# Attention scores in two query halves: 64x64 tiles of TensorE in place of 64x128 tiles

## The chip, the cores and the metric

The kernel runs on one NeuronCore of a Trainium2 chip. The metric is the device time of one execution in microseconds (us), as the median of three runs. Five engines work side by side and meet only at semaphores: TensorE (PE; its weight loads are listed apart as PEld), VectorE (DVE), ScalarE (ACT), GpSimd (POOL), and SyncE (SP), which issues the transfers.

## The reference, cut to what matters

The program computes two layers of a model on 4096 tokens. The longest stage, and the one that is changed, is a window attention with 8 heads of 64 channels, followed by a feed-forward, done twice (two layers). A query at position i of its block of 128 sees the keys of its own block up to itself and the keys of the block before from the same position on:

```
sim  = einsum('bhwid,bhwjd->bhwij', bq, bk)        # 128 queries x 256 keys
mask = (i < j) | (i > j + WINDOW) | (j == -1)      # WINDOW = 128
sim  = where(mask, -max, sim)
attn = softmax(sim);  out = einsum('bhwij,bhwjd->bhwid', attn, bv)
```

Counted inside the 256 keys (the block before and the own block), query i can see keys i to i + 128. Queries 0 to 63 thus see nothing beyond key 191, and queries 64 to 127 nothing before key 64: 192 keys for each half.

## The kernel before, in words

Four stages follow each other: tables and token statistics, a long convolution with its gate, the windows (`stage_windows`, from about 416 to 1715 us of the 1974), and a recurrence at the end. Only the windows are touched.

The stage of windows takes 16 turns, 8 chunks of 512 tokens for each of two layers. Each engine has its own instruction list, written out by hand in the order in which it runs (the functions below `@block.tensor`, `@block.vector`, `@block.scalar`, `@block.gpsimd`); an engine never overtakes itself, it waits on semaphores where it needs another's result. A turn has three parts on PE: the attention of chunk n (`attend`), its output projection with the queries, keys and values of chunk n+1, and the feed-forward of chunk n (`feed_forward`).

The attention of a chunk is cut into 16 units u: a block w of 128 queries with a pair of heads p. Two units form a step d, so there are eight score blocks per turn. The names that the prediction uses:

- S(d), the score block (`scores`, L1390 to L1401, matmuls on L1400). Units 2d and 2d+1, two heads each: four fp32 products of 128 queries (weights, 64 channels by 128 queries) with 256 keys (moving). Each fp32 product is two matmul records in the profile. The two heads of a pair lie on SBUF partitions 0 to 63 and 64 to 127, that is on two row tiles of the array, and go to two different PSUM banks. S(0) and S(1) of the next chunk are issued inside the feed-forward of this one (`first_scores`); S(2) to S(7) inside `attend`.
- mask(u) on DVE (L1683): adds the mask and finds the top, per head, from the PSUM bank.
- softmax(u) on ACT (L1863): the exponential with its sum, per head.
- inv(u) on DVE (L1691), and norm(u) on POOL (L1963): the reciprocal of the sums and the scaling of the probabilities.
- T(u) on PE (L1417): four transposes of 128x128. It waits for norm(u) and for the copy of T(u-2).
- copy(u) (L1697 on DVE for even units, L1870 on ACT for odd ones), and W(u) on PE (L1433): probabilities times values, in two column tiles of 64.

PE's own order inside `attend` is T(0), then for d = 2 to 7: S(d), T(2d-3), T(2d-2), W(2d-5), W(2d-4), and at the end T(13) to T(15) and W(11) to W(15) among the value products of the next chunk. DVE's order for each unit is mask(u), inv(u-1), and at u = 11 (and every fourth) `split_output` (L1702) behind inv(u-1). ACT's is softmax(u) and then copy(u-3) where that is odd, with `copy_output` (L1874) every fourth unit.

S(d) waits for the masks of step d-2, since the scores have two pairs of banks.

Of the kernel before, what the change touches and what calls it, by code (L numbers as in the profile page):

```python
# [23 lines left out]
P = 128  # L24
# [13 lines left out]
INNER = HEADS * HEAD  # L38
WINDOW = 128
QK_SCALE = 8.0  # L40
FF = 682
FFT = -(-FF // P)
FF_LAST = FF - (FFT - 1) * P

GATE_WEIGHTS = KT * HID + HID + HIDT * DIM
PIECES = 2 * CHUNKS
LAYER_WEIGHTS = -(-(KT * 3 * INNER + PAIRS * DIM + KT * 2 * FF + FFT * DIM) // PIECES) * PIECES
GATE_PIECE = GATE_WEIGHTS // PIECES
# [50 lines left out]
def dss_and_windows_and_decay(nc, a, out):  # L99
    ctx = ExitStack()  # L100
    with ctx:
        def sem(name):
            return ctx.enter_context(nc.semaphore(name))

        def keep(name, shape, dt=F32):
            return ctx.enter_context(nc.sbuf_tensor(name, shape, dt))

        m = {}

        for engine in ("sp", "dve", "act", "pool"):  # L110
            m[engine + "_turn"] = sem(engine + "_turn")
        m["ps"] = ctx.enter_context(nc.psum_tensor("banks", [P, 8, 512], F32))
        m["XT"] = keep("XT", [P, KT, TOKENS])
        m["ident"] = keep("ident", [P, P])

        m["layer_parts"] = keep("layer_parts", [P, 2, LAYER_WEIGHTS], BF16)
        m["gate_branch"] = nc.dram_tensor("gate_branch", [P, KT, TOKENS], F32).ap()
        m["next_layer"] = nc.dram_tensor("next_layer", [P, 2, LAYER_WEIGHTS], BF16).ap()
        with ExitStack() as stage:
            def sb(name, shape, dt=F32):  # L120
                m[name] = stage.enter_context(nc.sbuf_tensor(name, shape, dt))

            sb("ACC", [P, KT, TOKENS])
            sb("U", [P, TILES, P])
            sb("gate_parts", [P, 2, GATE_WEIGHTS], BF16)
            sb("Wdin", [P, KT, P])
            sb("cols", [P, 16])
            sb("n2", [P, 2, P])
            sb("Cr", [P, P])
            sb("Ci", [P, P])  # L130
            sb("S", [P, 2, 2 * P])
            sb("nPi", [P, P])
            sb("E", [P, 2, P])
            m["lags"] = nc.dram_tensor("lags", [P, 2 * P], F32).ap()
            m["Y1"] = nc.dram_tensor("Y1", [P, TOKENS], F32).ap()
            sb("hankel", [P, LAG_SLOTS, LAG_GROUP, P])
            m["lags_in"] = [sem(f"lags_in{s}") for s in range(2)]
            stage_tables_and_tokens(nc, a, m, sem)
            stage_lags_and_mix(nc, a, m, sem)
        stage_windows(nc, a, m, sem)  # L140
        stage_decay(nc, a, m, sem, out)
# [948 lines left out]
def stage_windows(nc, a, m, sem):  # L1090
# [14 lines left out]
    with ExitStack() as ctx:  # L1105
        def sb(name, shape, dt=F32):
            return ctx.enter_context(nc.sbuf_tensor(name, shape, dt))
# [4 lines left out]
        ps, XT = m["ps"], m["XT"]  # L1112
        parts = m["layer_parts"]
        to_wo = KT * 3 * INNER
        to_w1 = to_wo + PAIRS * DIM
        to_w2 = to_w1 + KT * 2 * FF
        wqkv = parts[:, :, 0:to_wo].rearrange("p r (k n) -> p r k n", k=KT)
# [17 lines left out]
        q_hat = sb("q_hat", [P, PAIRS, CHUNK])  # L1135
        kT = sb("kT", [P, PAIRS, WINDOW + CHUNK])
# [104 lines left out]
        def now(eng, signal, turn, k=None):  # L1241
            eng.wait_ge(signal.sem, signal.at(turn, k))
# [9 lines left out]
        def slots(g):  # L1252

            return slice(2 * (g % 2), 2 * (g % 2) + 2)
# [5 lines left out]
        def rk_banks(g):  # L1260

            return slice(0, 2) if g in (0, 3) else slice(6, 8)

        def score_bank(d, e):

            return 2 * ((d + 1) % 2) + e
# [73 lines left out]
        def _(pe):  # L1340
            mm, turn_over = nc.tensor.matmul, nc.tensor.transpose
# [50 lines left out]
            def scores(n, d):  # L1392

                if d >= EARLY // 2:
                    now(pe, s_masked, n, 4 * (d - EARLY // 2) + 4)
                for i in range(2):
                    w, p = divmod(2 * d + i, PAIRS)
                    for e in range(2):
                        rows = slice(e * HEAD, (e + 1) * HEAD)
                        last = mm(ps[:, score_bank(d, e), i * 2 * WINDOW:(i + 1) * 2 * WINDOW], q_hat[rows, p, w * P:(w + 1) * P],  # L1400
                                  kT[rows, p, w * P:w * P + 2 * WINDOW], start=True, stop=True)  # L1401
                last.then_inc(s_done.sem, 1)

            def first_scores(n, d):
                now(pe, unit_ready, n, 2 * d + 2)
                now(pe, carried, n)
                scores(n, d)

            def attend(n, next_made):
# [35 lines left out]
                for d in range(EARLY // 2, UNITS // 2 + 2):  # L1445
                    if d < UNITS // 2:
                        scores(n, d)
                    both(turn_probs, 2 * d - 3)
                    both(weigh_values, 2 * d - 5)
                    if next_made is not None and d >= UNITS // 2:  # L1450
                        now(pe, s_masked, n)
                        values(next_made, d - UNITS // 2)
# [22 lines left out]
            def feed_forward(n, layer, next_made):  # L1475
                now(pe, normed_ready, n)
                pe.wait_ge(ffn_in.sem, layer)
                for j in range(FFT):
# [3 lines left out]
                    elif next_made is not None:  # L1482
# [3 lines left out]
                        else:  # L1486
                            now(pe, rk_ready, next_made, 3)
                    for bank, first, done in ((2 + j % 2, FF, g_done), (4 + j % 2, 0, a_done)):
                        if j < 2 and bank >= 4 and next_made is not None:
# [87 lines left out]
        def _(dve):  # L1577
# [48 lines left out]
            def scale_unit(n, g):  # L1626
# [4 lines left out]
                if g % 2 == 0:  # L1631
                    v.scalar_tensor_tensor(q_hat[:, first:first + 2, :], ps[:, rk_banks(g), :], QK_SCALE * INV_NORM_MAX,
                                           with_cos[:, slots(g), :], ALU.min, ALU.mult).then_inc(unit_ready.sem, 1)
# [809 lines left out]
def constants():  # L2443
# [15 lines left out]
    for base_row in range(0, P, HEAD):  # L2459
        pairs[base_row:base_row + HEAD, 0, base_row:base_row + HEAD] = 1.0 / QK_SCALE**2  # L2460
        pairs[base_row:base_row + HEAD, 1, base_row:base_row + HEAD] = 1.0
# [12 lines left out]
def laid_out(x):  # L2474

    def tiles(v, n):
        padded = np.concatenate([v, np.zeros(n * P - v.shape[0], v.dtype)])
        return padded.reshape(n, P).T

    def layer(n):  # L2480
        both = lambda v: np.concatenate([v, v])[:, None]
        return np.concatenate([
            both(x["L0_ffn_q_scale"][n]), both(x["L0_ffn_k_scale"][n]), tiles(x["L0_ffn_ln_g"][n], KT),
            tiles(x["L0_ffn_ln_b"][n], KT), tiles(x["L0_ffn_b1"][n][:FF], FFT), tiles(x["L0_ffn_b1"][n][FF:], FFT),
            tiles(x["L0_ffn_b2"][n], KT)], axis=1)
# [40 lines left out]
```

## Time and profile before

| | |
|---|---|
| median of 3 runs | 1976.26 us (1974.76 to 1976.51) |
| the profiled execution | 1975.7 us, span of its instructions 1973.9 us |
| PE busy | 1778.2 us, 90% of the span |
| DVE, ACT, POOL busy | 1272.4 us (64%), 1120.8 us (57%), 588.2 us (30%) |
| L1400, the scores, busy on PE | 147.5 us, 1024 matmul records |
| L1417, the transposes | 154.9 us |
| L1433, probabilities times values | 143.4 us |

Busy time of a line is the union of its records, which overlap, so 1024 records of 408 ns cover 147.5 us and not 418. In a row of the timeline the first number is the start and the second the time until the group's last record ends. The time that a block costs PE is the distance from its start to the start of the next block; its last results land some 0.07 us after that.

### The profile page before, as it was taken

The numbers are of one execution on the slowest core, as the hardware profiler recorded it, in microseconds if no ns is written. First come the engines' busy times: TensorE is split into PE (matmuls) and PEld (weight loads), VectorE is DVE, ScalarE is ACT, GpSimd is POOL, SyncE is SP. The second block draws the span as 40 slices with busy tenths as digits, with TensorE's granted clock in tenths as the row PEclk, the third lists the DMA queues.
The fourth block names the chain that finished last, engine by engine and source line by source line (L and its number), as shares of the span: only waits on it lengthen the run. The fifth ranks groups of instructions, "written<-read, shape, count | busy, mean of one in ns | idle before, by whom it ended". The sixth has DMA issues, their size and how long they took to land. (4 is left out here: it accounts for less than half of the span.)

```text
span 1973.9 us, 33161 instructions
## 1 busy us (share of the span) xinstructions
PE 1778.2 (90%) x10296; PEld 930.0 (47%) x10296; DVE 1272.4 (64%) x2786; ACT 1120.8 (57%) x2430; POOL 588.2 (30%) x799
## 2 busy tenths in 40 slices
PE   3589999769999999999999999999999998668886
PEld 3444444344545545445454454554545545225555
DVE  7654554276585765857658577585675865238987
ACT  4733434455566655666656665666566655237774
POOL 1536757221322413314133141231422413100000
PEclk9889999879999999999999999999999999778998
DMA  3643132311121120211303212021120110211100
GB/s 102 180 124 98 49 97 67 92 44 44 22 64 28 35 50 14 64 41 23 95 17 103 45 22 64 15 49 43 21 64 21 43 43 1 68 43 54 64 22 33
DMA packets 74621, 106.76 MB, mean 54 GB/s; under 512 B 8512, under 2 KB 50240, under 8 KB 74304
## 3 DMA queue, kind: packets, MB, share of 16 engines
q1 hardware_dynamic: 74560, 106.01, 20.9%
q8 instruction: 30, 0.49, 0.1%
q14 instruction: 31, 0.25, 0.0%
HBM read 57.53 MB, written 14.90 MB: 37 GB/s over the span
## 5 line engine op out<-in xcount | busy, mean ns | idle before, releaser
L1863 ACT ACTIVATE norm_work<-masked,neg_top 128x256 f32<-128x256 f32 x512 | 254.5, 499 | 150.6 <-DVE neg_top L1683 82.5
L1963 POOL TENSOR_SCALAR norm_work<-norm_work,inv_sums 128x256 f32<-128x256 f32 x512 | 248.9, 499 | 275.8 <-DVE inv_sums L1691 275.8
L1972 POOL TENSOR_TENSOR wide<-hidden,wide 128x512 bf16<-128x512 f32 x96 | 126.1, 1320 | 580.5 <-ACT wide L1901 580.5
L1683 DVE CUSTOM_DVE_ANT_0 masked<-banks,mask 128x256 f32<-128x256 f32 x496 | 187.6, 418 | 55.0 <-PE banks L1400 54.6
L94 PE MATMUL banks<-oT,layer_parts 128*128 128x512 bf16 (+1 forms) x512 | 195.5, 382 | 6.3 <-DVE oT L1743 4.6
L95 PE MATMUL banks<-oT,layer_parts 128*128 128x512 bf16 (+1 forms) x512 | 194.7, 380 | 0.0
L96 PE MATMUL banks<-oT,layer_parts 128*128 128x512 bf16 (+1 forms) x512 | 194.6, 380 | 0.0
L1417 PE MATMUL banks<-ident,norm_work 128*128 128x128 f32 x1024 | 154.9, 283 | 25.2 <-ACT wide L1870 14.7
L1400 PE MATMUL banks<-kT,q_hat 64*128 64x256 f32 x1024 | 147.5, 408 | 6.2 <-DVE kT L1635 6.2
L1417 PEld LDWEIGHTS banks<-ident,norm_work 128*128 128x128 f32 x1024 | 109.5, 141 | 82.5 <-POOL norm_work L1963 45.2
L1433 PE MATMUL banks<-wide,V 128*64 128x128 f32 x2048 | 143.4, 280 | 0.0
L1611 DVE TENSOR_TENSOR with_cos<-raw,rope 128x1024 f32<-128x1024 f32 x64 | 92.5, 1446 | 47.4 <-ACT raw L1833 47.4
L1433 PEld LDWEIGHTS banks<-wide,V 128*64 128x64 f32 x2048 | 108.9, 136 | 27.8 <-issue 25.1
L1400 PEld LDWEIGHTS banks<-kT,q_hat 64*128 64x128 f32 x1024 | 89.8, 189 | 43.3 <-issue 21.1
L1070 POOL TENSOR_TENSOR hankel<-hg,hankel 128x512 bf16<-128x512 f32 x64 | 77.1, 1205 | 95.2 <-ACT hankel L1002 95.2
L1909 ACT ACTIVATE ge<-banks,ff_cols 128x512 f32<-128x512 f32 x96 | 64.3, 686 | 71.3 <-PE banks L96 71.1
L1697 DVE COPY wide<-banks 128x512 f32<-128x512 f32 x128 | 87.9, 686 | 19.5 <-PE banks L1433 18.0
L1617 DVE TENSOR_TENSOR halves_swapped<-halves_swapped,rope 128x1024 f32<-128x1024 f32 x64 | 82.6, 1291 | 22.8 <-DMA halves_swapped<-raw 22.8
L96 PE MATMUL banks<-shifted,layer_parts 128*128 128x512 bf16 x256 | 97.3, 380 | 0.0
L94 PE MATMUL banks<-shifted,layer_parts 128*128 128x512 bf16 x256 | 97.2, 380 | 0.0
L94 PEld LDWEIGHTS banks<-oT,layer_parts 128*128 128x128 bf16 (+1 forms) x512 | 50.2, 98 | 99.4 <-issue 31.5
L95 PE MATMUL banks<-shifted,layer_parts 128*128 128x512 bf16 x256 | 97.1, 379 | 0.0
(324 smaller groups left out, 3674.1 us busy)
## 6 DMA issues: line engine op xcount, KB each, us to landing
halves_swapped<-raw SPq DMA_DIRECT2D x256, 128.0 KB, 2.3
rope<-in_rope SPq DMA_DIRECT2D x64, 256.0 KB, 4.9
late<-in_weights SPq DMA_DIRECT2D x16, 523.0 KB, 5.2
next_layer<-late SPq DMA_DIRECT2D x16, 261.5 KB, 3.7
tk_x<-in_x SPq DMA_DIRECT2D x8, 512.0 KB, 4.1
layer_parts<-lags SPq DMA_DIRECT2D x8, 512.0 KB, 7.8
gate_branch<-ACC SPq DMA_DIRECT2D x8, 512.0 KB, 3.2
x_rows<-in_x SPq DMA_DIRECT2D x8, 512.0 KB, 4.0
```

What stands on the lines that cost most here:

```text
L94: nc.tensor.matmul(out, w(HI), x(HI), start=start, stop=False)
L95: nc.tensor.matmul(out, w(LO), x(HI), start=False, stop=False)
L96: return nc.tensor.matmul(out, w(HI), x(LO), start=False, stop=stop)
L1400: last = mm(ps[:, score_bank(d, e), i * 2 * WINDOW:(i + 1) * 2 * WINDOW], q_hat[rows, p, w * P:(w + 1) * P], kT[rows, p, w * P:w * P + 2 * ...
L1417: last = turn_over(ps[:, 4 + u % 2, at:at + P], probs[:, u % (DEEP + 1), e, b * P:(b + 1) * P], m["ident"][:, :])
L1433: last = mm(ps[e * HEAD:(e + 1) * HEAD, 6 + w % 2, p * P:(p + 1) * P], V[:, w + b, h * HEAD:(h + 1) * HEAD], probsT[:, u % DEEP, e, b, :], ...
L1611: v.tensor_tensor(with_cos[:, slots(g), :], raw[:, slots(g), :], table(2 * (g % 2)), ALU.mult)\
L1683: v.tensor_tensor_reduce(masked(u, e), ps[:, bank, at:at + 2 * WINDOW], mask_first[:, :] if first and w == 0 else mask[:, :], 1.0, -MASKED ...
L1697: v.tensor_copy(probsT_flat[:, u % DEEP, :], ps[:, 4 + u % 2, :]).then_inc(pt_even.sem, 1)
L1863: f(probs[:, u % (DEEP + 1), e, :], masked(u, e), ACT.Exp, scale=-1.0, bias=neg_top[:, u % DEEP, e:e + 1], accum_out=sums[:, w, h:h + 1]). ...
L1963: g.tensor_scalar(probs[:, u % (DEEP + 1), e, :], probs[:, u % (DEEP + 1), e, :], inv_sums[:, w, 2 * p + e:2 * p + e + 1], 1.0, ALU.mult, ...
L1972: g.tensor_tensor(hh[0:rows, LO, j, :], hidden[0:rows, j % 2, :], hh[0:rows, HI, j, :], ALU.subtract)\
```

## The change

`scores` issues each product as two: queries 0 to 63 of the block with keys 0 to 191, and queries 64 to 127 with keys 64 to 255. The weights of a product are 64 channels by 64 queries, the moving operand is 64 channels by 192 keys, and the output goes to PSUM partitions 0 to 63 or 64 to 127 of the bank. With two heads and two halves the four products of a unit lie on the four 64x64 tiles of the array. The PSUM columns that are not written (64 of 256 in each half) keep what stood there; the mask covers them. On PE each score block also begins with an increment of a semaphore of its own, `pe_turn`, which nobody waits for, as the other engines' lists have it at such places; what the block waits for is waited for there.

```diff
-        for engine in ("sp", "dve", "act", "pool"):
+        for engine in ("sp", "pe", "dve", "act", "pool"):
             m[engine + "_turn"] = sem(engine + "_turn")
...
                 if d >= EARLY // 2:
                     now(pe, s_masked, n, 4 * (d - EARLY // 2) + 4)
+                pe.sem_inc(m["pe_turn"], 1)
                 for i in range(2):
                     w, p = divmod(2 * d + i, PAIRS)
                     for e in range(2):
                         rows = slice(e * HEAD, (e + 1) * HEAD)
-                        last = mm(ps[:, score_bank(d, e), i * 2 * WINDOW:(i + 1) * 2 * WINDOW], q_hat[rows, p, w * P:(w + 1) * P],
-                                  kT[rows, p, w * P:w * P + 2 * WINDOW], start=True, stop=True)
+                        for half in range(2):
+                            queries = slice(half * HALF, (half + 1) * HALF)
+                            keys = slice(half * HALF, half * HALF + SEEN)
+                            last = mm(ps[queries, score_bank(d, e), i * 2 * WINDOW + keys.start:i * 2 * WINDOW + keys.stop],
+                                      q_hat[rows, p, w * P + queries.start:w * P + queries.stop],
+                                      kT[rows, p, w * P + keys.start:w * P + keys.stop], start=True, stop=True)
                 last.then_inc(s_done.sem, 1)
```

HALF is 64 and SEEN is 192. No instruction of DVE, ACT, POOL or SP changes, and no wait is added or taken away. On PE, at the start of a turn's attention, this stood in a row: T(0), S(2), T(1).

```order
L1417 MATMUL banks<-ident,norm_work 128x128 [waits wn_p_normed]
L1417 MATMUL banks<-ident,norm_work 128x128 x3
L1242 REGISTER_ALU
L1400 MATMUL banks<-kT,q_hat 128x256 [waits wn_s_masked]
L1400 MATMUL banks<-kT,q_hat 128x256 x3
L1417 MATMUL banks<-ident,norm_work 128x128 [waits wn_p_normed]
```

At the same place of the changed kernel (its lines lie 2 to 7 further down, so L1424 is the transposes' L1417):

```order
L1424 MATMUL banks<-ident,norm_work 128x128 [waits wn_p_normed]
L1424 MATMUL banks<-ident,norm_work 128x128 x3
L1244 REGISTER_ALU
L1406 MATMUL banks<-kT,q_hat 64x192 [waits wn_s_masked]
L1406 MATMUL banks<-kT,q_hat 64x192 x7
L1424 MATMUL banks<-ident,norm_work 128x128 [waits wn_p_normed]
```

Only the score block differs: eight products of 64x192 in place of four of 128x256, in the same place and behind the same wait. (Instructions that only touch a semaphore are not listed in such rows.)

## Rows read from the trace of the kernel before

**Rows 1.** The page, costliest groups: the score matmuls.
```profile
L1400 PE MATMUL banks<-kT,q_hat 64*128 64x256 f32 x1024 | 147.5, 408 | 6.2 <-DVE kT L1635 6.2
```

**Rows 2.** Busy time of each engine in one whole turn (columns: stretch, engines, clock).
```profile
584.00:665.15 81.15, 79.70 (x502) 40.19 (x501) 55.21 (x129) 50.22 (x119) 24.50 (x40) 1.00 0.18 39
```

**Rows 3.** Timeline of PE, feed-forward with S(0) (start, duration, what).
```profile
577.42 1.14 PE L1400 MATMUL banks<-kT,q_hat 64*128 64x256 f32 x8
578.48 1.90 PE L1516 MATMUL banks<-wide,layer_parts 128*128 128x512 bf16 x8
```

**Rows 4.** Timeline of PE, the attention behind it ([idle before <-releaser]).
```profile
586.91 1.13 PE L1400 MATMUL banks<-kT,q_hat 64*128 64x256 f32 x8
...
589.58 1.13 PE L1400 MATMUL banks<-kT,q_hat 64*128 64x256 f32 x8
590.88 0.63 PE L1417 MATMUL banks<-ident,norm_work 128*128 128x128 f32 x4 [0.16 <-ACT wide L1870]
591.73 0.65 PE L1417 MATMUL banks<-ident,norm_work 128*128 128x128 f32 x4 [0.21 <-POOL norm_work L1963]
...
593.33 1.13 PE L1400 MATMUL banks<-kT,q_hat 64*128 64x256 f32 x8
594.40 1.09 PE L1417 MATMUL banks<-ident,norm_work 128*128 128x128 f32 x8
...
596.44 1.14 PE L1400 MATMUL banks<-kT,q_hat 64*128 64x256 f32 x8
597.51 1.29 PE L1417 MATMUL banks<-ident,norm_work 128*128 128x128 f32 x8
...
599.75 1.14 PE L1400 MATMUL banks<-kT,q_hat 64*128 64x256 f32 x8
600.81 1.28 PE L1417 MATMUL banks<-ident,norm_work 128*128 128x128 f32 x8
602.02 1.09 PE L1433 MATMUL banks<-wide,V 128*64 128x128 f32 x16
603.05 1.13 PE L1400 MATMUL banks<-kT,q_hat 64*128 64x256 f32 x8
...
607.02 0.63 PE L1417 MATMUL banks<-ident,norm_work 128*128 128x128 f32 x4 [0.79 <-ACT wide L1870]
607.87 0.65 PE L1417 MATMUL banks<-ident,norm_work 128*128 128x128 f32 x4 [0.23 <-POOL norm_work L1963]
```

**Rows 5.** Timeline of PE in slices of 0.1 us inside S(6).
```profile
600.07 0.60 PE L1400 MATMUL banks<-kT,q_hat 64*128 64x256 f32 x4
...
600.50 0.38 PE L1400 MATMUL banks<-kT,q_hat 64*128 64x256 f32 x2
```

**Rows 6.** The same near 602.35, inside W: matmuls and weight loads.
```profile
602.02 0.55 PE L1433 MATMUL banks<-wide,V 128*64 128x128 f32 x6
602.18 0.25 PEld L1433 LDWEIGHTS banks<-wide,V 128*64 128x64 f32 x4
```

**Rows 7.** One line, L809 (duration min/median/max, first and last start).
```profile
L809 PE MATMUL banks<-layer_parts,U x128: 272/273/309, 103.8 to 107.4; 128*32 128x128 f32 x128
```

**Rows 8.** Timelines of DVE, ACT and POOL behind S(5).
```profile
596.59 0.57 ACT L1870 ACTIVATE wide<-banks 128x512 f32<-128x512 f32 x1
...
598.70 0.51 ACT L1863 ACTIVATE norm_work<-masked,neg_top 128x256 f32<-128x256 f32 x1
...
597.81 0.42 DVE L1683 CUSTOM_DVE_ANT_0 masked<-banks,mask 128x256 f32<-128x256 f32 x1 [0.22 <-PE banks L1400]
...
598.74 0.67 DVE L1702 TENSOR_TENSOR oT<-banks,oT 128x512 bf16<-128x512 f32 x1
599.33 0.41 DVE L1683 CUSTOM_DVE_ANT_0 masked<-banks,mask 128x256 f32<-128x256 f32 x1
...
600.01 0.16 DVE L1691 RECIPROCAL inv_sums<-sums 128x2 f32<-128x2 f32 x1
...
600.38 0.94 POOL L1963 TENSOR_SCALAR norm_work<-norm_work,inv_sums 128x256 f32<-128x256 f32 x2 [0.41 <-DVE inv_sums L1691]
```

## What was predicted before the changed kernel ran

> **What bounds the kernel now.** I read four views in this order. The page's costliest groups show the scores as 1024 matmul records that cover 147.5 us of PE [rows 1]. That is 128 score blocks (16 turns of 8) of 8 records each, so 1.15 us a block. The busy times by stretch then say which engine such a turn hangs on: in a turn of 81.15 us PE is busy 79.70, DVE 55.21, ACT 50.22, POOL 24.50, at the full clock of 2.4 GHz [rows 2]. So PE sets the length of a turn, with 1.45 us of idle time in it. PE's own timeline shows where that idle time is: all of it inside the attention. In the feed-forward S(0) goes from 577.42 to the next block's start at 578.48, without a gap [rows 3]. In the attention T(3) and T(4) start late by 0.16 and 0.21 us, the blocks of T(7), T(8) and of T(9), T(10) take 1.29 and 1.28 us where one that waits for nothing takes 1.09, and T(13) and T(14) start late by 0.79 and 0.23 us [rows 4]. The reader should see from this that a PE saving counts in full where PE never waits, and that in the attention a chain through DVE, ACT and POOL is just as long as PE's own work. The timelines of these three show the chain [rows 8].
>
> **What one score block costs, before and after.** S(6) starts at 599.75, the next block at 600.81: 1.06 us [rows 4]. Inside it the records start in rounds of two, at 599.75, 600.07 and, two rounds later, at 600.50 [rows 4, 5]. A round is (600.50 - 600.07)/2 = 0.215 us; the first takes 0.32, which is 0.105 more, the load of the first 128 weight columns that nothing hides; and behind the last round (600.50 to 600.81) there is 0.31, one round and 0.095 for the change to another tile shape. So 0.105 + 4 x 0.215 + 0.095 = 1.06. A round moves 256 columns, two tiles side by side.
>
> The new block has 16 records of 192 columns with four tiles, so again four rounds if all four tiles run at once. A round is then 0.215 x 192/256 = 0.161 us. The first weights have 64 columns. W has such weights: 1.03 us from 602.02 to 603.05 for 8 rounds of two records, of 128 columns each, so of 0.215/2 = 0.108 us, leaves 0.17, which is 0.095 for the shape and 0.075 before; half of 0.105, 0.053, is the other reading, and I take 0.055 [rows 4]. The new block is 0.055 + 4 x 0.161 + 0.095 = 0.79 us. It saves 0.27 us, and its results are complete 0.27 us earlier too.
>
> That four tiles run at once is what the trace of before doesn't show. It shows two row tiles at once (the rounds of S), two column tiles at once (W: 16 records in 8 rounds), and four column tiles of 32 at once: L809 has 128 records from 103.8 to 107.4 us, 28 ns each, where one alone would stream for 108 ns [rows 4, 5, 7]. The bounds of the new block are therefore 0.79 (four at once) and, if only two run at once, eight rounds: 0.055 + 8 x 0.161 + 0.095 = 1.44 us. I take the lower end, since each half of the arrangement stands in a row and the two heads write to different banks as before. The new rounds ask for a record every 40 ns; L809 got one every 28, so issuing doesn't limit them.
>
> The new increment of `pe_turn` costs PE's sequencer an instruction per block. What it waits for (the masks of step d-2) is several us old when it comes, S(6) waiting for masks of units 8 and 9 that were made behind S(4) of 593.33. Queued behind it are S(d) itself and all of PE. The sequencer works ahead of the array, so I cost it at nothing. If it did hold the array until the block before had drained, it would add about 0.07 us (the overhang of each block: S(6) runs 1.14, next start 1.06) and a start-up. No row shows such an instruction on PE; I bound it by 0 and 0.2 us per block, the upper end being 0.22, the time from a score block's end to the first mask on DVE, which passes such an increment [rows 8]. I take 0, and keep the other end as a rival.
>
> **What the saving is worth, block by block.** S(0) and S(1) lie in the gapless feed-forward: 0.27 each, 0.54 a turn.
>
> In the attention I follow the first unit of each step, since T(2d) sits in PE's next step right behind T(2d-1). Take S(5) at 596.44. It ends at 597.58, mask(10) starts 0.23 later at 597.81, softmax(10) at 598.70, inv(10) at 600.01, norm(10) at 600.38 and takes 0.94, to 601.32; T(10) starts at about 601.43, since W behind it starts at 602.02 and a T alone takes 0.59 [rows 4, 8]. The block T(9), T(10) is 1.28 long where an undisturbed one is 1.09 (that of 594.40), so PE stood 0.19 in front of T(10). This wait is the key. Both S(5) and S(6) lie between the start of S(5) and T(10), one in the chain and one in PE's own order beside it. If S(6) becomes 0.27 shorter, PE comes to T(10) 0.27 sooner and waits 0.27 longer. Only the shortening of the block at the head of the chain counts.
>
> - S(2) heads the chain to T(4), which waits (0.21): 0.27 gained. S(3) beside it: T(3) and T(4) wait for ACT and POOL, nothing gained.
> - S(4) from 593.33 to S(5) at 596.44 is 3.11 us without a wait; the same step as PE's work alone is 1.06 + 1.02 + 1.03. Gained: 0.27, and the chain from S(4) to T(8), which waits, is shorter by the same. S(5) beside it: nothing.
> - S(5) heads the chain to T(10). Here the gain gets lost: inv(10) at 600.01 stands behind mask(11), which stands behind `split_output` at 598.74 and inv(9), and that hangs on softmax(9) behind copy(5) at 596.59 on ACT, which follows softmax(8) and so S(4), not S(5). These move by 0.54 (S(2), S(4)), not by 0.81. S(6) beside it: nothing.
> - S(7) heads softmax(14), on which copy(11) and T(13) hang (0.79 of waiting), and T(14) with its 0.23: gained, 0.27.
>
> So three of the six blocks of the attention pay, 0.81 us, and behind T(14) everything to the end of the turn just follows. Per turn 5 x 0.27 = 1.35 us, over 16 turns 21.6 us. PE's waits in the attention would grow by 3 x 0.27 = 0.8 us a turn, from 1.45 to about 2.3. What is late next is thus the chain of softmax, with DVE's `split_output` in it. The sum against the profiled execution is 1975.7 - 21.6 = 1954.1 us. That execution lies 0.56 us below the median of the runs, so the median should be 1954.7. The clock stays at 1.00 in my sum: the longest new gap on PE is no longer than the 0.79 us that the turn has now at the full clock [rows 2, 4].
>
> One rule of the Trainium skill speaks against the change ("TensorE: Matmul & The Clock Gate", Part 3): a weight load overlaps a matmul in flight only where the two are in different row groups, and the two halves of a head are in the same one. In this trace it does not hold: W uses all 128 rows in both column tiles, and at 602.18 its weight loads run, 0.25 us for four, under matmuls that cover 602.02 to 602.57 [rows 6].
>
> **The rivals.** *Weights in the open.* The four tiles run at once, but the loads of 64 columns show in every round and not only in the first. A round is 0.161 + 0.055, the block 4 x 0.216 + 0.095 = 0.96, the saving 0.10; with the same five blocks 8 us, so 1968. For it: the first round of every block shows its load. Against it: the rounds behind it don't [rows 5]. The skill's rule above would do this here. The same time, 1967, comes out if in the attention no block pays, and only S(0) and S(1) do (0.54 x 16 = 8.6).
>
> *All eight pay.* If inv and norm come earlier than I have them, PE's 8 x 0.27 = 2.16 a turn is all gained: 34.6 us, 1942. Against it: the waits that stand already in front of T(3), T(4), T(8), T(10), T(13) and T(14).
>
> *Nothing to be seen.* The increment costs 0.2 us of the 0.27 in each block: 5 x 0.07 x 16 = 5.6 us, and with 0.27 of cost nothing is left: 1970 to 1976.
>
> *Slower.* The array doesn't take four 64x64 tiles at once but two; the block is 1.44 us, 0.38 longer. It decides from a round of 0.23 us on, where 0.055 + 4 x 0.23 + 0.095 passes 1.06. Per turn S(0) and S(1) cost 0.76; in the attention 6 x 0.38 = 2.28, less what PE waits there between S(3) and S(7) now, since longer blocks fill those waits first: 0.16 + 0.21 at T(3) and T(4), 0.24 behind S(3) (1.30 to the next start, not 1.06), and 2 x 0.2, together 1.0 [rows 4]. That leaves about 1.25. Together 2.0 us, over 16 turns 32: 2008. For it: no row has a tile that is cut both ways. Against it: each cut alone works at full rate.
>
> **How the numbers follow.** My forecast of five paying blocks gets 0.56 and by itself reaches from 1950 to 1959 (a saving of 0.21 to 0.32 a block). Weights in the open or nothing gained in the attention: 0.12, at 1967. All eight: 0.12, at 1942. Nothing to be seen: 0.07. Slower: 0.13. The range of 1941 to 1972 holds the first three and part of the fourth, and leaves out the slow one. What a measurement of this kernel can tell from no change is about 0.2%, 4 us. Faster by more than that: 0.56 + 0.12 + 0.12 = 0.80; within it 0.07; slower 0.13.
>
> **What would show it.** In the profile after, the score line should have 2048 records in blocks of 16 whose distance to the next start is 0.79 us, with starts in rounds of four, 0.16 apart. A turn should take 79.8 us. Each of the pairs T(3), T(4) and T(7), T(8) and T(9), T(10) should wait some 0.27 longer than now, T(13) still about 0.8. If the rounds hold only two records, the slow rival is true; if rounds are 0.2, weights are in the open; if the first record of a score block starts late though the block before has ended, it is the increment. If the blocks are 0.79 and a turn is 79.0, the chain was never in the way.

## The result, and the profile after

The changed kernel takes 1954.03 us (median of 4 runs, 1952.57 to 1962.1), the kernel before 1976.38 us beside it. The ratio is 0.9894 with a 95% interval of 0.9865 to 0.9924, so it is faster by 15 to 27 us, about 1.1%. The forecast was 1954.7.

The page's line of the scores, out of the costliest groups (busy, mean ns of one | idle before), answers to [rows 1]:

```profile
L1406 PE MATMUL banks<-kT,q_hat 64*64 64x192 f32 x2048 | 114.5, 340 | 6.3 <-DVE kT L1642 6.3
```

There are 2048 records in place of 1024, and they cover 114.5 us in place of 147.5. Busy time by stretch, for one whole turn (as [rows 2]):

```profile
583.00:662.93 79.93, 77.27 (x559) 38.85 (x564) 55.13 (x129) 50.18 (x119) 24.44 (x40) 1.00 0.18 39
```

A turn is 79.93 us long where it was 81.15, at the same clock of 1.00 of 2.4 GHz. That length can be read without any average: it is the distance between two blocks of L1529, the last one of the feed-forward, on PE's timeline.

```profile
583.04 3.08 PE L1529 MATMUL banks<-wide,layer_parts 128*128 128x512 bf16 x12
...
662.97 3.08 PE L1529 MATMUL banks<-wide,layer_parts 128*128 128x512 bf16 x12
```

In the traces of before and after this distance repeats from turn to turn within 0.02 us (the turns at the change of layer apart), which makes it a much finer gauge than the total. The total of one kernel scatters by 4 us (before) and by 10 us (after), and much of that lies outside the turns: the first score block starts at 415.5 us in the trace of before and at 418.8 in that of after, and between 413.0 and 419.2 in the experiments. The profiled execution of after is the 1962.1 us one. From the first score block to the mean of the last turn (the first matmul of `mean`) it needs 1238.1 us and before 1257.8, and the 19.7 us between them are close to 16 x 1.22. The two profiled executions as wholes lie only 13.6 us apart, so what lies outside this stretch took 6.1 us longer in the later one. The median moved by 22.4; the 2.7 us beyond the 19.7 are within that scatter, and no trace shows that the change made them. All experiments below are therefore read by their turn; all but the last two rest on one execution each.

PE's timeline of the attention (start, duration, [idle before <-releaser]) answers to [rows 4]:

```profile
586.63 0.88 PE L1406 MATMUL banks<-kT,q_hat 64*64 64x192 f32 x16
587.45 1.09 PE L1424 MATMUL banks<-ident,norm_work 128*128 128x128 f32 x8
...
589.06 0.88 PE L1406 MATMUL banks<-kT,q_hat 64*64 64x192 f32 x16
590.38 0.63 PE L1424 MATMUL banks<-ident,norm_work 128*128 128x128 f32 x4 [0.44 <-ACT wide L1877]
591.21 0.65 PE L1424 MATMUL banks<-ident,norm_work 128*128 128x128 f32 x4 [0.21 <-POOL norm_work L1970]
...
592.82 0.88 PE L1406 MATMUL banks<-kT,q_hat 64*64 64x192 f32 x16
...
595.68 0.88 PE L1406 MATMUL banks<-kT,q_hat 64*64 64x192 f32 x16
596.55 0.63 PE L1424 MATMUL banks<-ident,norm_work 128*128 128x128 f32 x4
597.39 0.65 PE L1424 MATMUL banks<-ident,norm_work 128*128 128x128 f32 x4 [0.21 <-POOL norm_work L1970]
...
599.00 0.88 PE L1406 MATMUL banks<-kT,q_hat 64*64 64x192 f32 x16
599.81 0.66 PE L1424 MATMUL banks<-ident,norm_work 128*128 128x128 f32 x4
600.68 0.65 PE L1424 MATMUL banks<-ident,norm_work 128*128 128x128 f32 x4 [0.21 <-POOL norm_work L1970]
...
602.29 0.88 PE L1406 MATMUL banks<-kT,q_hat 64*64 64x192 f32 x16
...
606.03 0.63 PE L1424 MATMUL banks<-ident,norm_work 128*128 128x128 f32 x4 [0.78 <-ACT wide L1877]
606.88 0.65 PE L1424 MATMUL banks<-ident,norm_work 128*128 128x128 f32 x4 [0.22 <-POOL norm_work L1970]
```

A score block is 0.81 us from its start to the next block's (586.63 to 587.45), where it was 1.06. Between the blocks:

| from ... to | before, us | after, us | gained |
|---|---|---|---|
| S(2) to S(3) | 2.67 | 2.43 | 0.24 |
| S(3) to S(4) | 3.75 | 3.76 | 0 |
| S(4) to S(5) | 3.11 | 2.86 | 0.25 |
| S(5) to S(6) | 3.31 | 3.32 | 0 |
| S(6) to S(7) | 3.30 | 3.29 | 0 |
| S(7) to T(14) | 4.82 | 4.59 | 0.23 |

With 0.25 each for S(0) and S(1) this is the 1.22 of a turn. Every saving of 0.25 between two blocks stands whole or is gone whole, and where it is gone the wait in front of a transpose has grown: T(3) waits 0.44 for ACT and not 0.16, and the pairs T(7), T(8) and T(9), T(10), which stand between S(5) and S(7), take 0.2 longer each from their first start to W's.

Inside a score block, in slices of 0.1 us or less at 602.6, 602.75 and 602.95 (as [rows 5]), with the weight loads at 602.6:

```profile
602.29 0.56 PE L1406 MATMUL banks<-kT,q_hat 64*64 64x192 f32 x8
...
602.50 0.50 PE L1406 MATMUL banks<-kT,q_hat 64*64 64x192 f32 x8
...
602.66 0.51 PE L1406 MATMUL banks<-kT,q_hat 64*64 64x192 f32 x8
...
602.50 0.15 PEld L1406 LDWEIGHTS banks<-kT,q_hat 64*64 64x64 f32 x4
```

Rounds start at 602.29, 602.50 and 602.66, with four records in each: eight records overlap a slice, four of one round and four of the next. All four tiles work at once, and the four weight loads of 602.50 run under the matmuls.

### The profile page after: what moved, and what is told of

The parts are those of the page before. It is cut to its first block and busy times, and to the rows that moved or that the text cites. A ratio compares the mean times of both kernels' runs of the same rounds, so it can differ in the third digit from the quotient of the medians.

```text
span 1960.3 us, 35205 instructions
## 1 busy us (share of the span) xinstructions
PE 1741.0 (89%) x11204; PEld 909.8 (46%) x11320; DVE 1273.0 (65%) x2786; ACT 1120.3 (57%) x2430; POOL 587.7 (30%) x799
## 5 line engine op out<-in xcount | busy, mean ns | idle before, releaser
L96 PE MATMUL banks<-oT,layer_parts 128*128 128x512 bf16 (+1 forms) x495 | 189.5, 383 | 5.7 <-DVE oT L1750 4.6
L97 PE MATMUL banks<-oT,layer_parts 128*128 128x512 bf16 (+1 forms) x497 | 189.4, 381 | 2.5 <-DVE oT L1709 1.7
L98 PE MATMUL banks<-oT,layer_parts 128*128 128x512 bf16 (+1 forms) x497 | 189.4, 381 | 0.8
L1424 PE MATMUL banks<-ident,norm_work 128*128 128x128 f32 x1024 | 156.6, 283 | 35.6 <-ACT wide L1877 18.8
L1424 PEld LDWEIGHTS banks<-ident,norm_work 128*128 128x128 f32 x1024 | 110.0, 141 | 89.9 <-POOL norm_work L1970 43.5
L1406 PE MATMUL banks<-kT,q_hat 64*64 64x192 f32 x2048 | 114.5, 340 | 6.3 <-DVE kT L1642 6.3
L98 PE MATMUL banks<-shifted,layer_parts 128*128 128x512 bf16 x255 | 96.9, 380 | 0.8
L96 PE MATMUL banks<-shifted,layer_parts 128*128 128x512 bf16 x256 | 97.2, 380 | 0.1
L1870 ACT ACTIVATION_READ_ACCUMULATOR norm_work<-masked,neg_top 128x1 f32 x512 | 96.5, 188 | 0.0
L1760 DVE SCALAR_TENSOR_TENSOR hidden<-banks,ff_cols,ge 128x512 f32<-128x512 f32 x96 | 69.9, 740 | 37.7 <-ACT ge L1916 22.9
```

The lines of the kernel that those rows point to most:

```text
L96: nc.tensor.matmul(out, w(HI), x(HI), start=start, stop=False)
L97: nc.tensor.matmul(out, w(LO), x(HI), start=False, stop=False)
L98: return nc.tensor.matmul(out, w(HI), x(LO), start=False, stop=stop)
L1406: last = mm(ps[queries, score_bank(d, e), i * 2 * WINDOW + keys.start:i * 2 * WINDOW + keys.stop], q_hat[rows, p, w * P + queries.start:w ...
L1424: last = turn_over(ps[:, 4 + u % 2, at:at + P], probs[:, u % (DEEP + 1), e, b * P:(b + 1) * P], m["ident"][:, :])
L1870: f(probs[:, u % (DEEP + 1), e, :], masked(u, e), ACT.Exp, scale=-1.0, bias=neg_top[:, u % DEEP, e:e + 1], accum_out=sums[:, w, h:h + 1]). ...
```

## The experiments

A turn's length in each, as the distance between two blocks of the feed-forward's last line:

| run | a turn, us | less than before | forecast by the theory |
|---|---|---|---|
| before | 81.15 | | |
| after | 79.93 | 1.22 | 1.35 |
| increment alone | 81.16 | 0 | 0 |
| halves, all 256 keys | 80.99 | 0.16 | 0.15 |
| whole queries, 192 keys | 80.10 | 1.05 | 1.1 |
| halves in S(3), S(5), S(6) | 81.13 | 0.02 | 0 |
| halves in S(0), S(1) | 80.63 | 0.52 | 0.50 |
| halves in S(2), S(4), S(7) | 80.69 | 0.46 | 0.75 |
| halves in S(2), S(4), S(6), S(7) | 80.43 | 0.72 | 0.75 |
| after, split later | 79.72 | 1.43 | 1.50 |
| after, values first | 78.63 | 2.52 | 2.8 to 3.8 |
| before, values first | 79.84 | 1.31 | 0.75 |
| after, values first and fill | 78.05 | 3.10 | 3.55 |
| the same, split later | 78.46 | 2.69 | 3.45 to 3.65 |

### What makes a score block shorter

The increment of `pe_turn` by itself, put into the kernel before:

```diff
+                pe.sem_inc(m["pe_turn"], 1)
                 for i in range(2):
```

> The kernel before with the increment of pe_turn in front of each score block and nothing else. Forecast's theory: PE's sequencer works ahead, the increment costs nothing, a turn stays at 81.15 us and a score block at 1.06. Rival (the increment holds the array until it has drained): blocks start 0.1 to 0.2 us later, in S(0) and S(1) above all, and a turn takes 81.6 to 82.2.

A turn took 81.16 us and the block 1.06, as before. The increment is free.

The halves without the shorter key range:

```diff
-                            keys = slice(half * HALF, half * HALF + SEEN)
+                            keys = slice(0, 2 * WINDOW)
```

> Halves of 64 queries on four 64x64 tiles, but each with all 256 keys (the result is the same, 64 masked keys more are computed per half). Theory: what saves is 192 columns instead of 256 in a round, and only a little the smaller first weights. Round 0.215, block 0.055 + 4 x 0.215 + 0.02 + 0.095 = 1.03, so 0.03 less than before, in five paying blocks 0.15: turn 81.0. Rival (the saving comes from smaller tiles as such, weights or drain): the block stays near 0.81 and the turn near 79.9.

A turn took 80.99, and S(5) on PE's timeline reads

```profile
596.69 1.09 PE L1406 MATMUL banks<-kT,q_hat 64*64 64x256 f32 x16
597.71 0.55 PE L1424 MATMUL banks<-ident,norm_work 128*128 128x128 f32 x3
```

which is 1.02 us to the next block. Cutting the queries in two by itself brings 0.04 per block, of the first weights. The other way round, with 192 keys but all 128 queries on two row tiles (the last 64 keys of each block are left out):

```diff
-                        for half in range(2):
-                            queries = slice(half * HALF, (half + 1) * HALF)
-                            keys = slice(half * HALF, half * HALF + SEEN)
+                        for half in range(1):
+                            queries = slice(0, WINDOW)
+                            keys = slice(0, SEEN)
```

> All 128 queries as weights on two row tiles, as before, but only the first 192 of the 256 keys (the last 64 keys of each block are left out of the scores, so this computes less). Theory: block 0.105 + 4 x 0.161 + 0.095 = 0.84, 0.22 less than before, in five paying blocks 1.1: turn 80.05. The rest to the changed kernel's 79.92 is the weights' first load. Rival (column tiles bring something of their own): block 0.9 or more, turn above 80.3.

A turn took 80.10, and S(5):

```profile
590.75 0.92 PE L1406 MATMUL banks<-kT,q_hat 64*128 64x192 f32 x8
591.61 0.65 PE L1424 MATMUL banks<-ident,norm_work 128*128 128x128 f32 x4
```

Its S(2) takes 0.85 to the next block. So 0.21 of the 0.25 is the number of columns and 0.04 the halves, by their shorter first load. The halves are worth nothing by themselves; they are what makes it right to leave out a quarter of the keys.

### Which blocks pay

Three kernels halve only some of the blocks. The edit is the same in each, with its own list:

```diff
-                        for half in range(2):
-                            queries = slice(half * HALF, (half + 1) * HALF)
-                            keys = slice(half * HALF, half * HALF + SEEN)
+                        for half in range(2 if d in (3, 5, 6) else 1):
+                            queries = slice(half * HALF, (half + 1) * HALF) if d in (3, 5, 6) else slice(0, WINDOW)
+                            keys = slice(half * HALF, half * HALF + SEEN) if d in (3, 5, 6) else slice(0, 2 * WINDOW)
```

> Halves only in S(3), S(5) and S(6) of each turn, the five other blocks whole as before. Theory of the chain: these are the blocks beside the chain, their shortening turns into waiting, turn 81.15 (as before). Rival (every block pays its share of the measured 1.23 us, 0.154 each, because PE is simply the bound for part of the time): turn 80.69.

81.13 us. Three blocks a turn are 0.25 us shorter and the turn is as long as before. PE's timeline shows S(5) and S(6) there:

```profile
596.52 0.88 PE L1406 MATMUL banks<-kT,q_hat 64*64 64x192 f32 x16
597.38 0.63 PE L1424 MATMUL banks<-ident,norm_work 128*128 128x128 f32 x4
598.21 0.65 PE L1424 MATMUL banks<-ident,norm_work 128*128 128x128 f32 x4 [0.21 <-POOL norm_work L1970]
...
599.82 0.88 PE L1406 MATMUL banks<-kT,q_hat 64*64 64x192 f32 x16
```

The start of S(6) is 3.30 us after that of S(5), as before; T(8) takes the gain as a wait for POOL.

> Halves only in S(0) and S(1), in the feed-forward. Theory: PE has no gap there, 2 x 0.25 us are gained, turn 80.65. Rival (0.154 each): 80.84; rival that the attention behind it starts earlier and waits longer for DVE: 81.15.

80.63 us: both blocks of the feed-forward pay in full.

> Halves only in S(2), S(4) and S(7). Theory of the chain: the heads of the three chains, each pays its whole 0.25 us, turn 81.15 - 0.75 = 80.40. Rival (0.154 for each block): turn 80.69.

80.69 us: the theory missed, and the rival had just this number. Two blocks' worth was gained, not three. On PE's timeline the third is lost between S(7) and T(14):

```profile
601.04 0.88 PE L1406 MATMUL banks<-kT,q_hat 64*64 64x192 f32 x16
601.86 1.36 PE L1424 MATMUL banks<-ident,norm_work 128*128 128x128 f32 x8
...
604.78 0.63 PE L1424 MATMUL banks<-ident,norm_work 128*128 128x128 f32 x4 [0.54 <-ACT wide L1877]
605.86 0.65 PE L1424 MATMUL banks<-ident,norm_work 128*128 128x128 f32 x4 [0.45 <-POOL norm_work L1970]
```

T(13) comes 3.74 us after S(7), as in the changed kernel, but T(14) stands 0.45 us for POOL and starts 4.82 after S(7), as before the change. DVE's timeline of the same run shows by what:

```profile
602.52 0.42 DVE L1690 CUSTOM_DVE_ANT_0 masked<-banks,mask 128x256 f32<-128x256 f32 x1
...
603.08 0.17 DVE L1698 RECIPROCAL inv_sums<-sums 128x2 f32<-128x2 f32 x1
603.16 0.67 DVE L1709 TENSOR_TENSOR oT<-banks,oT 128x512 bf16<-128x512 f32 x1
603.75 0.41 DVE L1690 CUSTOM_DVE_ANT_0 masked<-banks,mask 128x256 f32<-128x256 f32 x1
...
604.43 0.16 DVE L1698 RECIPROCAL inv_sums<-sums 128x2 f32<-128x2 f32 x1
```

The second mask of unit 14 lets DVE go at 602.87, but inv(13) starts only at 603.08: it waits for softmax(13), which hangs on S(6). Behind it come `split_output`, mask(15) and inv(14), in DVE's fixed order. With S(6) short as well this wait goes:

> Halves in S(2), S(4), S(6) and S(7). With 2, 4 and 7 alone a turn took 80.68 us, 0.28 more than forecast: S(7) did not pay. Theory now: T(14) hangs on two chains at once, one from S(7) and one from S(6) (softmax(13), split_output, mask(15), inv(14)), so that S(6) and S(7) pay 0.25 together only if both are short: turn 81.15 - 0.75 = 80.40. Rival (S(7) never pays, the changed kernel gains it elsewhere): 80.68.

80.43 us. T(14) hangs on a chain from S(7) and one from S(6) at once. S(6), which pays nothing to its own neighbour, is what lets S(7) pay. The 0.72 of these four and the 0.52 of S(0) and S(1) add up to 1.24, and all eight together bring 1.22. The rival that every block pays its share is out: 3, 5 and 6 together bring 0.02 where it asked for 0.46.

### What holds the rest back

`split_output` one unit later on DVE. In the kernel before it stands at u = 10 (and every fourth), behind mask(10) and inv(9), and not at u = 11 as the description ahead of the prediction has it; here it goes behind mask(11), inv(10) and copy(8):

```diff
-                    if u >= 10 and (u - 10) % PAIRS == 0:
-                        split_output((u - 10) // PAIRS)
+                    if u >= 11 and (u - 11) % PAIRS == 0:
+                        split_output((u - 11) // PAIRS)
```

> The changed kernel with split_output on DVE one unit later (behind mask(11), inv(10) and copy(8) instead of behind inv(9), and so for every fourth unit). Theory: at S(5) the gain was lost since inv(10) stands behind mask(11) and that behind split_output; with it out of the way norm(10) and T(10) come earlier by up to the 0.27 us, turn 79.92 - 0.27 = 79.65. The last split_output of a turn is on the way to the output projection and may come late by a little. Rival (T(10) waits for ACT or POOL and not for this): turn 79.9 or longer.

79.72 us, 0.21 better. The block T(9), T(10) shrinks from 1.45 us to 1.10:

```profile
595.26 1.17 PE L1424 MATMUL banks<-ident,norm_work 128*128 128x128 f32 x8
596.36 1.09 PE L1440 MATMUL banks<-wide,V 128*64 128x128 f32 x16
```

That is more than forecast, so it was `split_output` that had held T(10). But T(11) and T(12), which PE reaches sooner, wait 0.52 longer in their turn, and T(13) 0.37 less: a part of what is given here is taken by the next chain.

The larger step takes the transposes off the chain: on PE the value products go first.

```diff
-                    both(turn_probs, 2 * d - 3)
-                    both(weigh_values, 2 * d - 5)
+                    if d == EARLY // 2:
+                        both(turn_probs, 2 * d - 3)
+                        both(weigh_values, 2 * d - 5)
+                    else:
+                        both(weigh_values, 2 * d - 5)
+                        both(turn_probs, 2 * d - 3)
```

> The changed kernel with another order on PE: from step 3 on W(2d-5), W(2d-4) come ahead of T(2d-3), T(2d-2). Theory of the chain: T(2d) gets 1.02 us more between the head of its chain and its place on PE, the waits in front of T(4), T(8), T(10) and T(13) go, 1.5 to 2.5 us a turn, turn 77.4 to 78.4. W waits instead for the copies of transposes that were made one score block earlier, which I expect to be hidden but for W(1). Rival (ACT, with 50 us of work in the turn and almost all its time taken in the attention, is the bound there): the waits move to W, turn 79.5 to 80.

78.63 us, 1.30 better than the changed kernel, and short of the forecast by 0.2 to 1.2. The waits in front of the transposes are gone; new ones stand in front of W, for the copies of ACT (odd units) and of DVE (even ones):

```profile
596.37 0.88 PE L1406 MATMUL banks<-kT,q_hat 64*64 64x192 f32 x16
597.24 1.41 PE L1440 MATMUL banks<-wide,V 128*64 128x128 f32 x16
...
603.24 1.37 PE L1440 MATMUL banks<-wide,V 128*64 128x128 f32 x16 [0.72 <-ACT wide L1881]
```

W(1) stands 0.42 us for ACT's copy(1), W(11) 0.72 for ACT's copy(11). A pair of W takes 1.09 where nothing waits, so 0.3 us are lost inside each of the two blocks shown. This is W(8) and W(12), and the copy that they wait for is DVE's. For the first, W(7), W(8), the timelines of ACT, DVE and PE show:

```profile
596.60 0.59 ACT L1881 ACTIVATE wide<-banks 128x512 f32<-128x512 f32 x1
...
595.75 0.17 DVE L1702 RECIPROCAL inv_sums<-sums 128x2 f32<-128x2 f32 x1 [0.33 <-ACT norm_work L1874]
595.83 0.67 DVE L1713 TENSOR_TENSOR oT<-banks,oT 128x512 bf16<-128x512 f32 x1
...
597.18 0.67 DVE L1708 COPY wide<-banks 128x512 f32<-128x512 f32 x1
...
597.98 0.33 PE L1440 MATMUL banks<-wide,V 128*64 128x128 f32 x2
```

W(7) starts at 597.24, right behind ACT's copy(7), only 0.05 us late. W(8) could start at 597.67 and starts at 597.98, behind DVE's copy(8), which ends at 597.85. DVE has no gap from 595.75 on: inv(9), `split_output`, mask(11), inv(10) and copy(8) follow each other, and inv(9) at their head had waited 0.33 for softmax(9) on ACT, which from 592.67 to 598.32 has no gap above 0.04 us. Read so, ACT is full and DVE's fixed order hands its lateness on to W(8); no run here shortens ACT's work to test it.

The same order with the whole scores of before:

> The scores of before (whole, two row tiles, no increment) with W ahead of T from step 3 on, as in the run with values first, which took 78.63 us a turn. Theory of the chain: with the chain off PE's way all blocks pay but S(3), whose follower W(1) waits for ACT: 78.63 + 7 x 0.25 = 80.4. Rival (the halving is worth 1.23 a turn whatever the order): 79.86.

79.84 us, and here the theory fell. I had expected seven blocks to pay with the chain out of the way, 1.75 us; the halving is worth 79.84 - 78.63 = 1.21, the same as in the old order and what the rival said. The blocks that don't pay are others. S(3) loses its 0.25, since W(1) waits for ACT's copy(1) in both kernels. From S(6) it is 2.20 us to the end of W(8) in the halved kernel and 2.09 with whole scores,

```profile
595.26 1.13 PE L1400 MATMUL banks<-kT,q_hat 64*128 64x256 f32 x8
596.33 1.09 PE L1433 MATMUL banks<-wide,V 128*64 128x128 f32 x16
597.35 0.87 PE L1417 MATMUL banks<-ident,norm_work 128*128 128x128 f32 x6
```

where W(8) doesn't wait; so S(6) loses 0.36. S(7) gains 0.23 up to W(11), and 0.10 to 0.15 of that is gone behind it, in part at W(12). Which waits take the place of the chain is thus shown; that the two sums agree to 0.02 us is chance, as far as these runs tell.

The wait of 0.72 for ACT can be filled. The first value product of the next chunk needs a bank that is free once mask(13) is made:

```diff
+                    if next_made is not None and d == UNITS // 2:
+                        now(pe, s_masked, n, 2 * UNITS - 4)
+                        values(next_made, 0)
...
-                    if next_made is not None and d >= UNITS // 2:
+                    if next_made is not None and d == UNITS // 2 + 1:
                         now(pe, s_masked, n)
-                        values(next_made, d - UNITS // 2)
+                        values(next_made, 1)
```

> The changed kernel with W ahead of T from step 3 on, and the first value product of the next chunk put at the head of step 8, where PE still waited 0.8 us for a copy by ACT (its bank is free once mask(13) is made, and that is what it waits for). Theory: the 0.79 and the 0.28 us of waiting in front of W(11) and W(12) go: turn 78.63 - 1.07 = 77.6, total 1976.3 - 16 x 3.55 = 1920 us. Rival (the wait moves on to T(14) or T(15), whose norm comes from S(7) on): turn 78.3 to 78.6, total 1932 to 1936.

78.05 us a turn and 1928.46 us in all (median of 4, 1926.38 to 1931.47), 0.976 of before with an interval of 0.9735 to 0.9784. Half of the expected gain came, and neither the forecast (77.6) nor the rival (78.3 or more, by a wait in front of T(14) or T(15)) was met. W(1) still waits 0.42 for ACT's copy(1) and W(8) 0.31 for DVE's copy(8); behind the filled place W(13) now waits 0.32, since ACT, idle there, can copy only once T(13) is done, and W(14) 0.18 for DVE's copy(14). This is faster than both kernels.

> The same with split_output on DVE one unit later. Theory: with W ahead of T nothing on PE hangs on inv(10) and inv(14) any more, so this is worth under 0.1 us a turn: 77.5 to 77.7. Rival (the chain still binds in places): 77.2 to 77.4; or slower, 77.8 and more, since the last split_output is what the output projection waits for.

78.46 us a turn, 1934.98 us: slower than without by 0.41 a turn, which was a rival's number, though for another reason than that rival gave (the output projection waiting for the last `split_output`). With W ahead of T, W(8) comes sooner, and its bank, the one of block 0, is free only once `split_output` of block 0 is done; in the later place that stands behind copy(8). The summary of waits over one turn names it (in total, times, longest):

```profile
PE banks L1440 <- DVE oT L1716: 0.4, 1, 0.4
```

W(8) starts 1.03 us behind W(7) where it was 0.75, which is 0.28 of the 0.41; 0.13 more are lost at W(12), whose bank waits in the same way.

## Why the prediction was right, and where it was not

- **The block.** Forecast 0.79 us, saving 0.27; measured 0.81, saving 0.25. The term that was too small is mainly the stagger inside a round: the four records of a round start 0.007 us apart, so that the last one starts and ends 0.02 after the first; the group of eight at 602.50 lasts 0.50, which is a round of 0.163, one record of 0.323 and this 0.02. The Trainium skill has such a term ("TensorE: Matmul & The Clock Gate", Part 3, Measured speedup vs the span model: about 4 ns for each further tile); an estimate of the block by it is 0.806 us, and the trace has 0.007 in its place. Before the change two records of a round stood 0.007 apart, so 0.014 of the 0.02 is new; four rounds of 0.163 and not 0.161 add 0.006. By five blocks and 16 turns the 0.02 is 1.6 us of the 21.6 forecast; the traces show 19.7.
- **Four tiles at once.** Right: rounds of four, 0.16 us apart. The slow rival (two at a time, 1.44 us) is out.
- **Weights in the open.** Not seen: the loads at 602.50 run under matmuls of the same rows, and the rounds are 0.16, not 0.22. The rule of the Trainium skill that the prediction weighed ("TensorE: Matmul & The Clock Gate", Part 3, overlap only between row groups) doesn't hold for these tiles, by these two numbers.
- **The increment.** Free, shown by itself.
- **S(0), S(1).** 0.52 for 0.50 to 0.54.
- **Five of eight pay, through a chain in the attention.** The sum held, 1.22 of 1.35, and the block's size makes up the difference, but one of its five terms did not stand as argued (below). S(3), S(5) and S(6) alone bring nothing, as said.
- **The step that failed** is "S(7) heads softmax(14) ... gained, 0.27", with S(6) worth nothing. S(7) pays only where S(6) is short too, since inv(14) stands on DVE behind inv(13), which hangs on S(6). The changed kernel shortens both, so the sum did not show it: with S(2), S(4) and S(7) alone 0.46 us came and not 0.75, and S(6) besides them brought 0.26 more.
- **`split_output`** was named as what loses S(5)'s gain at T(10). Moving it gave 0.35 back there, of which the turn keeps 0.21.
- **PE's waits** were to grow from 1.45 to about 2.3 us a turn; the distances between the blocks give 8 x 0.25 - 1.22 = 0.78 more, so 2.2. The turn of 79.93 has 2.66 outside PE's records, but some of these are missing in this trace: it has 559 of them, where 502 + 64 = 566 are due.
- **The agreement of 1954.03 with 1954.7** is closer than the argument deserves, and in part luck: the turns give 19.7 us where 21.6 were forecast, and the other 2.7 of the measured 22.4 are within the scatter of what lies outside them.

## What to carry to other kernels

When an engine is 98% busy in a stretch, its instructions still don't all pay for being shorter: one that sits beside a chain through other engines only lengthens the wait behind it. To find out which, follow the chain backwards from each wait and ask which blocks lie in it and which beside it, and mind that a fixed order on another engine can tie one block's gain to a second one's. Moving the waiting instruction later in its engine's order was worth more here than the shorter instruction itself (1.30 us a turn against 1.22), and a shorter instruction comes from fewer moving columns, not from smaller tiles.

## What the runs showed of the hardware

- Tiles cut both ways work at full rate: four 64x64 fp32 tiles at once, with a round of 0.163 us for 192 columns where two 64x128 tiles need 0.215 for 256. The columns set the round, whether two tiles work or four: four tiles with 256 columns took 0.216 (halves, all 256 keys) and two with 192 took 0.163 (whole queries, 192 keys).
- The first weight load of a block shows, the later ones don't: the first round is 0.05 us longer than the others with 64 columns of weights (0.214 against 0.163 in the changed kernel) and 0.105 with 128 (0.32 against 0.215 in the kernel before).
- A semaphore increment in PE's list cost nothing that 81.16 against 81.15 us could show.
